# Transposes of the identity in five of TensorE's early waits of a decoder layer

## What was changed

A new function `keep_busy` transposes the identity matrix (128 columns each) a given number of times into a bank that nobody reads at that time. It is called in five places of TensorE's list: 22 times before `t1(0)` (the wait for the identity is moved ahead of it), 6 times behind it, 18 times ahead of `k_context(1)`, 8 times behind `t1(1)` and 24 times ahead of `resid(1)`, there with a wait for the last reader of the bank. Nothing of the results changes.

```diff
+            def keep_busy(bank, count):
+
+                for n in range(count):
+                    pe.transpose(bank[:, 0:P], ident[:], ident[:])
+
...
+            pe.wait_ge(s_ident, 2)
+            keep_busy(pS[1], 22)
             t1(0)
+            keep_busy(pS[1], 6)
             for c in range(2):
                 xr(0, c)
             for c in range(2):
@@ -1233,10 +1241,12 @@
             y(0, 0)
             v_context(0, 0)
             y(0, 1)
+            keep_busy(pS[1], 18)
             for c in range(2):
                 k_context(1, c)
             resid(0, 0)
             t1(1)
+            keep_busy(pS[1], 8)
             xr(1, 0)
             t2(0)
             xr(1, 1)
@@ -1256,6 +1266,9 @@
             router(0)
             for c in range(2):
                 half_of_gate_up(0, c)
+
+            pe.wait_ge(kctx_taken.sem, kctx_taken.all(1))
+            keep_busy(pF[3], 24)
             for c in range(2):
                 resid(1, c)
             t1(2)
```

## The computation

```python
x = x + attn(layernorm(x))    # recurrence
#   xr, y = split(x @ W_xy.T); xc = causal_conv(xr)      (4 taps)
#   gates = block_diagonal(xc) + bias; h = rg_lru_scan(xc, gates)
#   out = (gelu(y) * h) @ W_resid.T
x = x + xattn(layernorm(x), ctx, ctx)
#   k = [ctx, x] @ wk.T; v = [ctx, x] @ wv.T
#   out = softmax((x @ wq.T) @ k.T / 16) @ v @ wo.T
x = x + ffn(layernorm(x))
#   weights = golden_weights(x @ Wr)                     (tokens x 8)
#   out = sum over e of weights[:, e] * ((silu(x @ Wg[e]) * (x @ Wu[e])) @ Wd[e])
```

## The kernel as it stood

| what | value |
|---|---|
| median of 3 runs | 461.89 us |
| profiled execution, its time | 461.94 us |
| its span | 460.2 us |
| mean granted clock | 0.985 |
| PE busy | 428.8 us (93%) |
| DVE busy | 254.9 us (55%) |
| ACT busy | 242.1 us (53%) |
| POOL busy | 175.2 us (38%) |
| granted clock 30 to 32 us, 40 to 43 us, 71 to 77 us | 0.50 |
| PE waits before 7.33 us and before 10.00 us | 7.33 us, 1.53 us |
| PE waits before 29.03, 39.61 and 73.18 us | 3.84, 1.57, 4.65 us |
| ACT busy in 50 to 55, 55 to 60, 60 to 65, 65 to 70 us | 4.91, 4.95, 4.91, 4.94 us |

### Profiler output for the unedited kernel

How to read it: one execution, slowest core, us unless ns; L and a number is a source line. 1 busy time by engine, 2 the same in 40 slices (tenths; PEclk the granted TensorE clock), 3 DMA queues, 4 the chain that set the end, 5 groups by cost and what they waited for, 6 DMA issues and landing times.

```text
span 460.2 us, 6930 instructions
## 1 busy us (share of the span) xinstructions
PE 428.8 (93%) x2544; PEld 360.1 (78%) x2544; DVE 254.9 (55%) x648; ACT 242.1 (53%) x378; POOL 175.2 (38%) x161
## 2 busy tenths in 40 slices
PE   2967975999999999999999999999999999999996
PEld 1836564867987767977898879889898898988886
DVE  4565846867778476866566656534243243434324
ACT  2582993679745896668933555332342425224331
POOL 1113430444542222342183346352335623625353
PEclk9988997999999999999999999999999999999999
DMA  8512030001300002002010001020001020100502
GB/s 268 190 48 68 1 114 2 0 10 61 115 2 1 1 0 93 1 1 68 2 64 6 1 0 70 1 69 1 0 1 68 1 70 0 70 1 2 182 1 68
DMA packets 8833, 19.85 MB, mean 43 GB/s; under 512 B 992, under 2 KB 5600, under 8 KB 8800
## 3 DMA queue, kind: packets, MB, share of 16 engines
q1 hardware_dynamic: 8224, 18.88, 12.4%
q10 hardware_dynamic: 576, 0.54, 0.4%
HBM read 17.32 MB, written 2.10 MB: 42 GB/s over the span
## 4 chain that ended last, share of the span: by engine, by line
PE 80%; ACT 4%; DVE 2%; issue 1%; POOL 1%; POOLq 0%; DVEq 0%
PE bank L1009 59%; PE bank L1001 14%; PE bank L1060 2%; PE bank L1022 2%; PE bank L1157 1%; PE bank L1139 1%; POOL w_lo L358 1%; ACT vs L617 0%; ACT w_hi L665 0%; DVE x_all L1537 0%; POOLq L90 0%; DVE h_raw L1642 0%; PE bank L1146 0%; ACT L636 0%; ACT L564 0%
## 5 line engine op out<-in xcount | busy, mean ns | idle before, releaser
L364 POOL TENSOR_TENSOR h_lo<-h_raw,h_hi 128x512 fp32r<-128x512 f32 x64 | 81.7, 1288 | 188.5 <-ACT h_hi L673 188.5
L1009 PE MATMUL bank<-x3t_hi,w_hi 128*128 128x512 f32 (+1 forms) x320 | 113.6, 355 | 1.8 <-POOL x3t_lo L352 0.8
L1009 PE MATMUL bank<-x3t_hi,w_lo 128*128 128x512 f32 (+1 forms) x320 | 111.1, 347 | 0.0
L1009 PE MATMUL bank<-x3t_lo,w_hi 128*128 128x512 f32 (+1 forms) x320 | 111.1, 347 | 0.0
L669 ACT ACTIVATE h_raw<-bank 128x512 f32<-128x512 f32 x64 | 38.1, 597 | 118.5 <-PE bank L1009 118.4
L1642 DVE TENSOR_TENSOR h_raw<-bank,h_raw 128x512 f32<-128x512 f32 x64 | 43.8, 688 | 91.5 <-ACT h_raw L669 74.7
L1653 DVE SCALAR_TENSOR_TENSOR x_all<-bank,combine,x_all 128x256 f32<-128x256 f32 x128 | 55.5, 478 | 38.9 <-PE bank L1009 38.3
L1009 PE MATMUL bank<-w_hi,h_hi 128*128 128x256 f32 x256 | 74.0, 289 | 0.1
L1009 PE MATMUL bank<-w_hi,h_lo 128*128 128x256 f32 x256 | 71.5, 279 | 0.0
L1009 PE MATMUL bank<-w_lo,h_hi 128*128 128x256 f32 x256 | 71.5, 279 | 0.0
L1009 PEld LDWEIGHTS bank<-x3t_hi,w_hi 128*128 128x128 f32 x320 | 60.5, 189 | 10.9 <-issue 3.2
(11 more groups left out here) (130 smaller groups left out, 620.4 us busy)
## 6 DMA issues: line engine op xcount, KB each, us to landing
w_raw<-w_experts SPq DMA_DIRECT2D x14, 768.0 KB, 4.3
out<-x_all SPq DMA_DIRECT2D x8, 256.0 KB, 5.2
x_all<-x SPq DMA_DIRECT2D x1, 1792.0 KB, 11.9
ctx_in<-ctx_t SPq DMA_DIRECT2D x3, 512.0 KB, 4.4
w_raw<-w_xy SPq DMA_DIRECT2D x2, 256.0 KB, 5.5
w<-w_stage ACTq DMA_DIRECT2D x1, 512.0 KB, 5.5
w_att<-w_attention SPq DMA_DIRECT2D x1, 512.0 KB, 6.7
ctx_in<-ctx_t SPq DMA_DIRECT2D x2, 256.0 KB, 5.1
```

The source lines that it names most:

```text
L364: pool.tensor_tensor(hidden(h_lo, n, f), hidden(h_raw, n, f), hidden(h_hi, n, f).bitcast(F32), ALU.subtract).then_inc(hlo_done.sem, 1)
L1009: last = pe.matmul(dst, p(k), q(k), start=(n == 0), stop=(n == 3 * C - 1))
```

## A guess before measuring

TensorE was taken to set the pace from about 80 us; savings of 1.2, 1.6, 1.6 and 2.0 us make 6.4, less 0.5 for ScalarE: 461.9 - 5.9 = 456.0 us, range 453.2 to 459.2.

## Measured

Faster: a run takes 1.2% less time than it did.

The changed kernel takes 455.58 us (median of 4 runs, 454.70 to 456.88) against 461.75 us before: a ratio of 0.9878, 95% interval 0.9851 to 0.9905, 6.2 us less. Timed again later, beside 19 runs of the kernel before, it took 454.24 us (5 runs, 453.91 to 455.47), a ratio of 0.9858 with the interval 0.9839 to 0.9878. The profiled execution took 454.74 us with a span of 453.0 us.

The account below looks back on a forecast made before the run.

Parts of the forecast that it names:

- the start: Block 0's slow x_r product and eight key products: about 2.5 us to save, of which 1.2 us was counted.
- The late part passes an early saving on whole: From about 80 us TensorE sets the pace, so what is saved before comes off the end almost whole.
- the key products of block 1: Key products for block 1 at 29.03 us: 5.40 us would become 3.8 us, saving 1.6 us.
- the x_r products of block 1: x_r product at 40.07 us, running at 0.63 us each: 1.6 us saved over its slow stretch of 3.5 us.
- the residual: Block 1's sixteen residual products at 73.18 us: 5.75 us would become 3.8 us, saving 2.0 us.
- ScalarE: Nearly saturated from 50 to 72 us, it may swallow some of the middle savings; 0.5 us taken off.
- These fit into the waits: Added transposes fit waits: 24 (3.3 us) into 4.65 us, 18 (2.5 us) into 3.84 us, 22 before 7.33 us.
- The strongest way to the other side: Fillers fail to hold the clock, delay work about 1.5 us at two places: 464.9 us; slower by over 0.5%: 0.03.

## Review

### Why the prediction was right

**The main cause.** With transposes in its waits, TensorE's clock mostly no longer stands at half while the products run that others wait for. In the profiled pair, eight products for the context's keys of block 0 take 1.89 us and not 3.46 us, those of block 1 3.70 us and not 5.40 us, and the sixteen residual products of block 1 3.62 us and not 5.75 us. At the start the clock still fell, and five of the first twelve x_r products stayed slow. What is won comes off the end because from 80 us on TensorE is the bound: the third block's transposes begin 7.17 us earlier and the span ends 7.2 us earlier. The kernel took 455.58 us against 461.75 us, and 454.24 us against 461.27 us when both were timed again. With the same waits and a single transpose at each place it took 461.32 us, against 461.12 us for the kernel before (2.7 us less at most, by the interval): it is the amount of filler that brings the gain, not the moved waits.

**The late part passes an early saving on whole: right.** The prediction argued from 304.15 busy us in the last 310 us. After the change it is 296.97 of 303 us, and nothing won before 80 us was given back. In ten traces of this kernel and its variants the span ends 380.4 to 381.1 us after block 2's first transposes start, wherever they start.

**The terms of the sum.** It was 1.2 us for the start, 1.6 for the key products of block 1, 1.6 for the x_r products of block 1, 2.0 for the residual, less 0.5 for ScalarE: 5.9 us. The profiled pair shows 2.2, 1.7, 1.6 and 2.1 us for the four, less 0.5 us at another place: 7.2 us. The first timing of four runs gave 6.2 us and the later one 7.0 us. So the mechanism was right and the sum some 1 us too small for the traces; that the forecast of 456.0 us lay within 0.5 us of the first median, 455.58 us, is partly luck.

- The start was sized too low for the profiled pair. The prediction held back half of it for VectorE's convolutions and a weight transfer. In the traces the first x_r product starts no earlier (10.05 us against 10.00 us), but the weight fold behind the key products starts at 13.84 us and not 16.02 us, and the gates, the scan and the next context transfer follow it. With the start's 28 transposes left out and the others kept, the kernel took 456.21 us, 2.2 us more by its ratio (0.7 to 3.6 us) than the 454.24 us of all five. The term is a draw all the same: from the first x_r product to the weight fold the six traces with one transpose or none there took 4.6 to 6.1 us (6.02 us in the profile before), the four with the 28 transposes 3.3 to 5.2 us, and the two means lie 1.6 us apart.
- ScalarE swallowed nothing, against the 0.5 us taken off for it. Busy to 4.9 of every 5 us from 50 to 70 us before, it still let all through: block 0's transposes of the attention's result come 5.5 us earlier, like what stands ahead of and behind them. From `k_new(0)` to the experts' start all ten traces take 20.9 us. The reason, as far as the trace before shows it: at 42.53 us ScalarE had stood idle for 3.80 us, waiting for the x_r product of block 1, so its dense stretch begins with a product that had itself moved.
- One cost was left out. In the changed kernel's profile block 0's expert products ran at half clock (59.91 to 65.17 us, 5.26 us for what took about 3 us before), the 24 transposes behind them ended late, and the residual began 5.04 us earlier and not 5.52 us. The prediction had priced only that they fit into the wait of before; 0.5 us was the bill.

**"These fit into the waits" was right as to room and wrong as to sufficiency.** The counts leave 1.8 to 2 us of idleness in some waits, and the clock can fall there. With the 24 transposes ahead of the residual as the only ones, 2.02 us stayed idle in the execution traced, one of the slowest, and the residual took 5.41 us; the runs gained 0.75 us by their medians, interval from 2.2 us gained to 0.1 us lost. With 40, reaching up to the residual, it took 3.62 us, and the kernel was faster by 1.4 us (0.8 to 1.9 us). It was not more because the 40 ended 1.05 us after the residual's last input was ready. With the two places around the first transposes as the only ones, the clock was at 0.50 from 9 to 14 us after an idle 2.19 us, and no gain was measured (at most 1.7 us).

Counted over the ten traces: block 1's x_r products ran fast in all five traces with the 8 transposes ahead of them and in two of the five without; the residual of block 1 in four of the five with 24 or 40 and in one of the five without; the key products of block 1 in two of the five with the 18 and in none of the five without. A single transpose is counted as none. The fillers raise the chance of full clock and don't ensure it.

**Adding up places came out for all of them at once only.** Alone the two places at the start gained 0.0 us, the two around the key products and transposes of block 1 gained 2.0 us, and the one ahead of the residual 0.75 us: 2.8 us together (by the ratios 3.1 us, give or take 2.3), against the 6 to 7 us of the whole. Leaving out the last one cost 3.4 us (1.9 to 4.9), leaving out the start 2.2 us (0.7 to 3.6). Part of this can hardly be the doing of the place: the transposes ahead of the residual run some 40 us after the key products of block 1, and yet these were slow in the trace without them. The same instructions meet the fall of the clock at different moments in different executions: the kernel before ran `k_context(1)` in 5.40 us, while with 40 transposes added only much later it took 6.61 us. A term read from one trace is one draw. Each variant has one trace, so how often each fall occurs isn't known; what makes up the missing 3 to 4 us stays open.

**The strongest way to the other side** was that fillers do not hold the clock and delay real work, 464.9 us. Both halves were seen, but small: the delay is 0.5 us at one place (1.05 us with 40 transposes in place of 24), and the clock did fall behind fillers: at the start it slowed five x_r products, and in block 0's expert products it cost little.

The Trainium skill, "TensorE: Matmul & The Clock Gate", Part 4 on the PE-mode transpose, would have borne that way out: it says that full clock does not engage for transposes in that mode, since they don't count as TensorE activity in the same way. The runs here disagree: the 22 transposes at the start, with nothing before them, take 0.477 us for the first and 0.273 us each for the last, all 22 in 3.98 us, and with 40 transposes filling the wait the residual is fast. Part 1 of the same page says that the moment of the change of clock is not tied to the kernel's start and differs by run; slow stretches that begin at different moments in the traces agree with that. Whether it also makes the spread of 31 runs of the kernel before, 457.44 to 463.06 us, is not shown.

### What to carry to other kernels

Where TensorE bounds the rest of a kernel, a wait ahead of a critical product can cost twice: the wait, and the product at half clock. Price both, and if filler is used, let it reach up to the product but not beyond. Here 24 transposes left 2 us idle and the product slow, and 40 kept it fast but ended 1.05 us too late, half of what they saved. When a kernel's clock falls at different moments in different executions, judge parts of a change by timed runs of the whole with one part left out, not by one trace nor by parts alone, and look up which of the timed runs a trace is: two here were the slowest of their kernel and one the second slowest.

### What the runs showed that was not expected

- A fall of the clock can come where it costs little. In both traces with all five places it falls where block 0's expert products begin (61 to 63 us at 0.50, in a run of 454.24 us), and `resid(1)` comes when the clock is up again. That is no protection by itself: in the three traces with only the start, only the middle pair, and all but the last place, the clock fell during these products too, and again at `resid(1)`, behind 3.15 to 3.27 us of idleness.
- The profile's clock column reads 1.00 at the start of the kernel before, although its first x_r products come every 0.21 us at 10 us and every 0.12 us at 22 us. For the first slow stretch it is the spacing that tells, not the column. So the mean granted clocks, 0.985 before and 0.987 after, do not measure what the change did.
- The length of the idle time alone does not decide whether the clock falls. Behind the same 1.57 us of idleness block 1's x_r products were slow in three traces (before, only the start, only the last place) and fast in one (only the last place, with 40 transposes). `resid(1)` was slow behind 2.02 us of idleness and fast behind 2.08 us. Ahead of `k_context(1)`, 1.79 and 1.82 us left it fast (3.70 us), and 1.86 and 1.94 us slow (5.40 us).
